# Dispatch logits of a soft mixture: 128 contraction rows plus 64 rows held twice, 5 products for 6

### What does this kernel compute?

```python
xn = _l2norm(x, axis=2)
phin = scale * _l2norm(phi, axis=0)
logits = jnp.einsum('bld,des->bles', xn, phin)
d_w = jax.nn.softmax(logits, axis=-1)
c_w = jax.nn.softmax(logits.reshape(b, l, E * S), axis=-1)
slots = jnp.einsum('bld,bles->besd', xn, d_w)
```

### What was edited?

The 192 features are laid out as 128 partitions (chunk 0) and the last 64 features twice, in partitions 0 to 63 and 64 to 127 (chunk 1). Of the slot matrix `phins` holds: 0 the rounded part of the first 128 features, 1 their rest, 2 the rounded part of the last 64 in the lower half and their rest in the upper half. Against plane 2 a product with the doubled rounded tokens gives hi·hi plus hi·lo at once, and one with the doubled rest of the tokens gives lo·hi (and also lo·lo, which was not computed before). A column group takes 5 products of 128 rows in place of 6 of 96 rows. The loads of `phin` and of the turned tokens become three transfers each; the other operations of the split and of the norm keep their number of columns and get 128 partitions, and the rest of `phins` is made in two operations of 1,024 columns in place of one of 2,048.

```diff
--- before.py
+++ after.py
@@ -623,13 +623,13 @@
             return ctx.enter_context(nc.sbuf_tensor("dsp_" + name, shape, dt))
 
         ident = sb("ident", [128, 128])
-        ones = sb("ones", [DC, DC])
-        phin = sb("phin", [DC, 2, SLOTS])
-        phins = sb("phins", [DC, 2, 2, SLOTS], F32R)
-        scale = sb("scale", [DC, 1])
+        ones = sb("ones", [128, 128])
+        phin = sb("phin", [128, 2, SLOTS])
+        phins = sb("phins", [128, 3, SLOTS], F32R)
+        scale = sb("scale", [128, 1])
         xn = sb("xn", [128, 2, 2, D])
-        xnT = sb("xnT", [DC, 2, 2, N])
-        xnTs = sb("xnTs", [DC, 2, 2, N], F32R)
+        xnT = sb("xnT", [128, 2, 2, N])
+        xnTs = sb("xnTs", [128, 2, 2, N], F32R)
         e = sb("e", [128, 2, 2, SLOTS])
         dw = sb("dw", [128, 2, 2, SLOTS])
         m = sb("m", [128, 2, E0])
@@ -646,8 +646,8 @@
                  "phin_hi xn_hi xn_lo t_in0 t_in1")
         block = ctx.enter_context(nc.Block())
         s_in, t_in = (s["in0"], s["in1"]), (s["t_in0"], s["t_in1"])
-        sq = dw[0:DC, 0, :, :]
-        nrm = dw[0:DC, 1, 0, :]
+        sq = dw[:, 0, :, :]
+        nrm = dw[:, 1, 0, :]
 
         def run(eng, turn):
 
@@ -660,15 +660,21 @@
         @block.sync
         def _(sp):
             sp.dma_start(ident[:, :], t["ident"]).then_inc(s["consts_in"], 16)
-            sp.dma_start(phin[:, :, :], t["ffn_phi"].rearrange("(c p) e s -> p c (e s)", p=DC)).then_inc(s["consts_in"], 16)
-            sp.dma_start(scale[:, :], row_bc(t["ffn_scale"], DC)).then_inc(s["consts_in"], 16)
+            phi = t["ffn_phi"].rearrange("d e s -> d (e s)")
+            sp.dma_start(phin[:, 0, :], phi[0:128, :]).then_inc(s["consts_in"], 16)
+            for half in range(2):
+                sp.dma_start(phin[64 * half:64 * half + 64, 1, :], phi[128:D, :]).then_inc(s["consts_in"], 16)
+            sp.dma_start(scale[:, :], row_bc(t["ffn_scale"], 128)).then_inc(s["consts_in"], 16)
 
             def load(b, u):
                 sp.dma_start(xn[:, u, 0, :], t["xn_dram"][b, NPATCH:N, :]).then_inc(s_in[u], 16)
                 sp.dma_start(xn[0:NPATCH, u, 1, :], t["xn_dram"][b, 0:NPATCH, :]).then_inc(s_in[u], 16)
 
             def load_turned(b, u):
-                sp.dma_start(xnT[:, u, :, :], t["xnT_dram"][b, :, :, :].rearrange("c p n -> p c n")).then_inc(t_in[u], 16)
+                rows = t["xnT_dram"][b, :, :, :].rearrange("c p n -> (c p) n")
+                sp.dma_start(xnT[:, u, 0, :], rows[0:128, :]).then_inc(t_in[u], 16)
+                for half in range(2):
+                    sp.dma_start(xnT[64 * half:64 * half + 64, u, 1, :], rows[128:D, :]).then_inc(t_in[u], 16)
 
             def store(b):
                 sp.wait_ge(s["cwT_out"], 3 * b + 3)
@@ -693,18 +699,20 @@
         def _(dve):
             ch = Chain(dve, s["chain"])
             nc.vector.memset(ones[:, :], 1.0).then_inc(s["ones_ready"], 1)
-            dve.wait_ge(s["consts_in"], 48)
+            dve.wait_ge(s["consts_in"], 80)
             nc.vector.tensor_tensor(sq, phin[:, :, :], phin[:, :, :], ALU.mult).then_inc(s["sq_ready"], 1)
             dve.wait_ge(s["norm_ps"], 1)
 
-            nc.vector.tensor_scalar(nrm, psum[0:DC, 0:2, :].rearrange("p a b -> p (a b)"), 1e-24, None, ALU.max).then_inc(s["norm2"], 1)
+            nc.vector.tensor_scalar(nrm, psum[:, 0:2, :].rearrange("p a b -> p (a b)"), 1e-24, None, ALU.max).then_inc(s["norm2"], 1)
             dve.wait_ge(s["root"], 1)
             ch.link(nc.vector.reciprocal(nrm, nrm))
             ch.link(nc.vector.tensor_scalar(nrm, nrm, scale[:, :], None, ALU.mult))
-            ch.link(nc.vector.tensor_tensor(phin[:, :, :], phin[:, :, :], nrm.unsqueeze(1).to_broadcast([DC, 2, SLOTS]), ALU.mult))
-            nc.vector.tensor_copy(phins[:, 0, :, :], phin[:, :, :]).then_inc(s["phin_hi"], 1)
+            ch.link(nc.vector.tensor_tensor(phin[:, :, :], phin[:, :, :], nrm.unsqueeze(1).to_broadcast([128, 2, SLOTS]), ALU.mult))
+            nc.vector.tensor_copy(phins[:, 0:3:2, :], phin[:, :, :]).then_inc(s["phin_hi"], 1)
             dve.wait_ge(s["phin_hi"], 1)
-            nc.vector.tensor_tensor(phins[:, 1, :, :], phin[:, :, :], phins[:, 0, :, :].bitcast(FP32), ALU.subtract).then_inc(s["phin_ready"], 1)
+            nc.vector.tensor_tensor(phins[:, 1, :], phin[:, 0, :], phins[:, 0, :].bitcast(FP32), ALU.subtract).then_inc(s["phin_ready"], 1)
+            nc.vector.tensor_tensor(phins[64:128, 2, :], phin[64:128, 1, :], phins[64:128, 2, :].bitcast(FP32),
+                                    ALU.subtract).then_inc(s["phin_ready"], 1)
 
             def rest(b, u):
                 dve.wait_ge(s["xn_hi"], b + 1)
@@ -766,7 +774,7 @@
             nc.scalar.activation(nrm, nrm, ACT.Sqrt).then_inc(s["root"], 1)
 
             def round_off(b, u, k):
-                act.wait_ge(t_in[u], 16 * k + 16)
+                act.wait_ge(t_in[u], 48 * k + 48)
                 act.wait_ge(s["logits"], b)
                 nc.scalar.copy(xnTs[:, 0, :, :], xnT[:, u, :, :]).then_inc(s["xn_hi"], 1)
 
@@ -814,10 +822,11 @@
             pe.wait_ge(s["sq_ready"], 1)
             for k in range(2):
                 for c in range(2):
-                    mm = nc.tensor.matmul(psum[0:DC, k, :], ones[:, :], sq[:, c, k * HALF:k * HALF + HALF],
+                    rows = D_ROWS[c]
+                    mm = nc.tensor.matmul(psum[:, k, :], ones[0:rows, :], sq[0:rows, c, k * HALF:k * HALF + HALF],
                                           start=(c == 0), stop=(c == 1))
             mm.then_inc(s["norm_ps"], 1)
-            pe.wait_ge(s["phin_ready"], 1)
+            pe.wait_ge(s["phin_ready"], 2)
 
             def logits(b, u, k):
                 pe.wait_ge(s["xn_lo"], b + 1)
@@ -825,10 +834,10 @@
                 for tile in range(2):
                     at = TILE_AT[tile]
                     for k in range(2):
-                        parts = [(c, xp, fp) for xp, fp in ((0, 1), (1, 0), (0, 0)) for c in range(2)]
+                        parts = ((1, 1, 2), (0, 0, 1), (0, 1, 0), (1, 0, 2), (0, 0, 0))
                         for n, (c, xp, fp) in enumerate(parts):
                             mm = nc.tensor.matmul(psum[:, 2 * tile + k, :], xnTs[:, xp, c, at:at + 128],
-                                                  phins[:, fp, c, k * HALF:k * HALF + HALF], start=(n == 0), stop=(n == len(parts) - 1))
+                                                  phins[:, fp, k * HALF:k * HALF + HALF], start=(n == 0), stop=(n == len(parts) - 1))
                 mm.then_inc(s["logits"], 1)
 
             def slots(b, u, k):
```

### What does the profiler show before the change?

How to read it: one execution, slowest core, us unless ns; L and a number is a source line. 1 busy time by engine, 2 the same in 40 slices (tenths; PEclk the granted TensorE clock), 3 DMA queues, 4 the chain that set the end, 5 groups by cost and what they waited for, 6 DMA issues and landing times. The chain is left out here.

```text
span 2359.9 us, 27091 instructions
## 1 busy us (share of the span) xinstructions
PE 1923.7 (82%) x8466; PEld 1433.1 (61%) x8466; DVE 936.5 (40%) x1920; ACT 611.7 (26%) x995; POOL 350.6 (15%) x496
## 2 busy tenths in 40 slices
PE   3995699999599999997885688888826977699991
PEld 2553355554499999996774466666615655466660
DVE  3653655554122222221334665665512335122222
ACT  1000133332344444441001333433303101012220
POOL 0110011111011111111010111111100001622220
PEclk9876788887699999998887666666657996799995
DMA  4222011111344344443663000000046000111112
GB/s 111 58 66 70 4 44 44 42 44 38 91 127 127 128 128 131 129 130 106 185 194 92 18 14 13 20 13 13 15 128 173 0 3 6 52 30 42 43 39 96
DMA packets 196201, 165.54 MB, mean 70 GB/s; under 512 B 27571, under 2 KB 183487, under 8 KB 196116
## 3 DMA queue, kind: packets, MB, share of 16 engines
q1 hardware_dynamic: 175652, 136.68, 20.5%
q0 software_dynamic: 11424, 20.23, 2.6%
q10 hardware_dynamic: 9072, 7.96, 1.2%
HBM read 115.24 MB, written 51.88 MB: 71 GB/s over the span
## 5 line engine op out<-in xcount | busy, mean ns | idle before, releaser
L1032 PE MATMUL banks<-exp_w,exp_hT 128*128 128x192 f32 x1536 | 254.6, 326 | 0.0
L1032 PEld LDWEIGHTS banks<-exp_w,exp_hT 128*128 128x128 f32 x1536 | 251.2, 190 | 2.4
L1020 PE MATMUL banks<-exp_sls,exp_w1s 128*128 128x512 f32 x960 | 232.4, 400 | 13.9 <-DVE exp_sls L983 13.9
L1020 PEld LDWEIGHTS banks<-exp_sls,exp_w1s 128*128 128x128 f32 x960 | 183.0, 192 | 51.2 <-issue 14.6
L969 ACT ACTIVATE exp_hT<-banks,exp_b1T 128x512 f32<-128x512 f32 x192 | 132.1, 688 | 261.2 <-PE banks L1020 261.2
L830 PE MATMUL banks<-dsp_phins,dsp_xnTs 96*128 96x512 f32 x384 | 135.2, 529 | 21.7 <-DVE dsp_phins L707 16.1
L979 DVE TENSOR_TENSOR exp_w1s<-exp_w,exp_w1s 128x768 fp32r<-128x768 f32 x32 | 30.6, 958 | 304.6 <-ACT exp_w1s L959 304.6
L2453 PE MATMUL banks<-ff_wguT,moe_xsT 96*128 x368 | 130.8, 499 | 14.3 <-ACT moe_xsT L2349 14.0
L843 PE MATMUL banks<-dsp_dw,dsp_xn 128*128 128x512 f32 (+3 forms) x256 | 138.3, 653 | 1.6 <-ACT dsp_cwT L793 1.6
L945 POOL DMA_DIRECT2D eo_dram<-exp_eo x128 | 70.7, 553 | 447.3 <-DVE exp_eo L993 436.6
L830 PEld LDWEIGHTS banks<-dsp_phins,dsp_xnTs 96*128 96x128 f32 x384 | 102.2, 271 | 49.7 <-DVE dsp_phins L707 17.0
(11 more groups left out here) (357 smaller groups left out, 3090.0 us busy)
## 6 DMA issues: line engine op xcount, KB each, us to landing
exp_w<-in_L_ffn_w_dram SPq DMA_DIRECT2D x32, 576.0 KB, 4.4
exp_w<-in_L_ffn_w_dram SPq DMA_DIRECT2D x32, 384.0 KB, 6.0
exp_w<-in_L_ffn_w_dram SPq DMA_DIRECT2D x64, 192.0 KB, 6.7
eo_dram<-exp_eo POOLq DMA_DIRECT2D x128, 96.0 KB, 5.8
cmb_eo<-eo_dram SPq DMA_DIRECT2D x16, 768.0 KB, 6.1
cwT_dram<-dsp_cwT SPq DMA_DIRECT2D x16, 612.0 KB, 4.9
cmb_cw<-cwT_dram SPq DMA_DIRECT2D x16, 612.0 KB, 4.4
cwT_dram<-ffn_blank SPq DMA_DIRECT2D x1, 4508.0 KB, 35.8
```

The source lines that it names most:

```text
L1020: mm = nc.tensor.matmul(psum[:, j, :], w1s[:, wp, 128 * j:128 * j + 128], sls[:, xp, c, :], start=(n == 0), stop=(n == len(parts) - 1))
L1032: mm = nc.tensor.matmul(psum[:, 6 + n, a * D:a * D + D], hT[:, u, j, at:at + 128], w2[:, u, j, :], start=(j == 0), stop=(j == HJ - 1))
```

### How long did it take before?

| what | value |
| --- | --- |
| time, median of 3 runs (lowest to highest) | 2363.63 us (2362.41 to 2378.55) |
| profiled execution, its own time / its span | 2361.55 us / 2359.9 us |
| TensorE busy | 1923.7 us, 82% of the span |
| VectorE / ScalarE / GpSimd busy | 936.5 / 611.7 / 350.6 us |
| logits' products (L830), 384 of them | 135.2 us busy, mean 529 ns |
| TensorE busy from 300 to 540 us | the whole stretch |
| granted TensorE clock, mean of the execution | 0.818 of full speed |
| dispatch, first logits to last transposes | about 259 to 596 us |

### What was predicted before the run?

TensorE was taken to bound the dispatch at 20.1 us a turn. From 2363.6 us, 17 us came off for products and clock and 1 us was added for transfers: 2348 us, range 2334 to 2357 us.

### Faster or slower?

The kernel now needs 0.85% less time.

The changed kernel takes 2344.86 us, median of 7 runs (2342.23 to 2351.08), against 2363.63 us before (2362.41 to 2378.55): ratio 0.9915, 95% interval 0.9897 to 0.9933, 18.8 us less. The profiled execution took 2351.08 us (span 2349.4 us), the slowest of the seven, 10.5 us less than the profiled one of before (2361.55 us, span 2359.9 us).

What follows compares the result with a forecast made beforehand.

Steps and rivals of the forecast that it cites:

- Within 1%: Whole kernel: the measured time lies within 1% of the time before; chance 0.84.
- the start: Before the first norm: two more transfers cost about 0.44 us each to issue, 1 us together.
- Products go off the turn of a bound TensorE: Dispatch logits: four products fewer a turn at 0.227 us save 0.91 us a turn, 14.5 us over 16 samples.
- The clock term: Dispatch turns: clock falls lie differently against a shorter turn, so 1.05 us a turn, 17 us, in place of 14.5 us.
- Rows of contraction cost nothing: Dispatch logits: each product runs over 512 columns and is worth the distance between neighbours, whatever rows it contracts.
- The added transfers have a turn of slack: Dispatch loop: the added transfers for turned tokens have a turn of slack; no cost was counted.
- The danger named: Dispatch slots: half-speed stretch covers 2 us more every turn, costs 1 us, cancels the gain: 2364 us; no separate chance given.

### Why was the prediction right, and where its sum was not?

**Time.** 2348 us was forecast, 2334 to 2357 as the range; 2344.9 us was measured. "Within 1%" was the likeliest case and came true (0.85% faster). The sum behind it was right in its largest term and too small in two others, the clock (a gain) and the start (a cost). These two errors offset each other in part, so that the forecast came within 3.1 us is partly luck.

**The main cause.** TensorE has 64 products of 512 columns fewer in a stage that it bounds, the dispatch: its loop of logits (first logits to last) went from 294.5 to 269.3 us. The four products fewer in a turn are worth 0.23 us each at full clock (measured with the transposes replaced by dense products, where the clock stays up: turns of 16.92 and 15.99 us), so 60 products in 15 turns make 14 us. The rest, some 11 us in that trace, is the granted clock: at half speed (1.2 GHz) for 96.5 us of the loop before and 71.4 us after. Half of that difference, 12.6 us, is the most that it can give back. In second traces of both kernels it was 96.3 and 85.9 us, with one long stretch at half clock in the changed one, and the clock gave back about 3 us. The longer start took back 3.1 us in the first pair of traces and 4.3 us in the second; from the last logits on, 1.9 and 1.3 us were gained. In all, the two traced dispatches lost 24.0 and 14.2 us (368.6 to 344.6 and 367.7 to 353.5), on either side of the 18.8 us between the medians.

**Products go off the turn of a bound TensorE: right.** The forecast took 0.227 us each, 14.5 us in all, from the fast tail of the logits; 0.23 us was measured.

**The clock term was mis-sized.** The forecast allowed 2.5 us for the falls of the clock lying differently (17 in place of 14.5); the two traces give about 11 and about 3 us. It was a guess; what moves the clock is told in the next two points.

**"Rows of contraction cost nothing": true of a product's pace, false of the clock.** Over 96 rows and over 128 the products follow one another every 0.427 us at half clock and every 0.232 to 0.233 us at full clock. But with 32 rows of zeros added to the products of the kernel before, and all six products kept, the time fell to 2340.4 us, ratio 0.9886 (0.9869 to 0.9904), as much as with the whole change. In the new layout with six products, 128 rows took 2342.0 us and 96 of the 128 rows took 2370.3 us. The clock falls between 2.2 us before and 1 us after the first logits product, so on the 3.5 us of transposes or just behind them, and comes back under the logits. In eight traces of the dispatch (four of each width, the last 14 turns of each), all 56 turns with 96-row products had a fall; of the 56 turns with 128-row products 13 had none. How long a fall lasted went by where it began. In these turns, with 96 rows every fall up to 0.14 us after the first product lasted 6.8 us and every one from 0.20 us after it 3.4 us; with 128 rows every fall up to 0.85 us before the first product lasted 6.8 us and every one from 0.78 us before it 3.4 us. So the wider products shorten the half-clock stretch that begins at the same place and, with six of them, let whole turns pass at full clock, 17.2 us each. The weight loads widened together with the products; which of the two keeps the clock up was not tried.

**Two causes that do not add.** The shorter turn moves the falls against the logits, the wider products move the place from which a fall is short. With 96 rows, six to five products brought 2364 to 2343.5 us; at six products, 96 to 128 rows brought 2366 to 2340.4 us; both together gave 2344.9 us. With five products the last 14 turns look alike at either width: 9 falls of 3.4 us and 5 of 6.8 us, against 2 and 12 in the kernel before, and turns of 18.4 and 18.3 us on average (first traces). So beside the shorter turn the wider rows of the change as made brought little: its loop took 269.3 us, that of five products over 96 rows 271.9 us, and the start, longer by 3.1 us, took that back. At 128 rows the removal of a product bought nothing that can be told apart (2342.0 or 2340.4 us with six, 2344.9 and 2346.9 with five): it takes away 14 us of work and loses about as much, since with five products 27 of 28 turns had a fall (the other one began at half clock already), and with six only 15 of 28. Which turn lengths are spared was read from the traces, not worked out; why five products were not spared stays open. Only the zero rows and the new layout were tried as ways to widen.

**The start cost 3.1 us, not 1.** The two more transfers cost the 1 us of the forecast in the first pair of traces (1.05 us later for the first operation on the slot matrix; 2.0 us in the second). Missed were the products of the norm: over 128 columns of ones they took 8.05 us, over 96 columns 6.38 us. The wider block of ones was in the diff.

**"The added transfers have a turn of slack": wrong, without effect.** In the kernel before, the load of a sample's turned tokens was issued only about 6 us ahead of its rounding (4.8 to 6.7 us), not a turn; with three transfers the rounding in 8 turns waited for the load last, 0.7 us past the end of the logits at 401.6 us. VectorE needs the rounded part only 3.8 us later, so nothing came of it.

**The danger named, a shorter turn that moves the half-speed stretch over every turn's slots and cancels the gain, did not come.** In the last 14 turns of the changed kernel the falls begin at most 1.7 us ahead of the logits, on the transposes, and the slots take 8.2 us at full clock in all but the last turn (15.6 us there, in the kernel before as well) and one other, whose reason stays open: the second trace has a stretch at half clock, 20.5 us long, over the first slots (13.4 us in place of 8.2), once in the launch. Its traced dispatch took 353.5 us against 344.6. The Trainium skill, TensorE: Matmul & The Clock Gate, section "Part 1: The HAM clock gate (the "warmup" mystery)", says that the block that watches TensorE and sets its clock runs freely and does not start anew with the kernel, so that the number of slow products changes from run to run; these two traces agree with it, and so do the 228 us ahead of the dispatch, granted 0.84 in one trace and 0.75 in another of the same code.

### What carries over to other kernels?

Where TensorE is the bound and its granted clock is not 1.00, price a change twice: by the products it removes at the full-clock distance (here 0.23 us for 512 columns), and by what it does to the clock, because wider products can be worth as much as fewer ones (here 26 us for rows of zeros alone). Before rewriting operands to save products, try the cheap version: fill the contraction up to 128 rows with zeros and see whether the clock rises. Cut both traces at the same marks before comparing them, as unchanged stages moved by 10 us here, and take a second trace when the explanation hangs on the clock.

### What did the runs show of the hardware that was not expected?

Rows of zeros raise the granted clock: 0.93 over 300 to 540 us with 128 rows of which 32 are zeros, against 0.84 with 96 rows and the same data and number of products. TensorE was busy the whole of both stretches, so its busy share tells nothing of this. Apart from a few long ones near the start of the loop (10 to 20 us), the stretches at half clock inside the loop lasted either 3.4 or 6.8 us, and a shift of under 0.1 us in where a fall began against the logits was enough to go from one to the other (6.8 us at 0.14 us after the first product, 3.4 us at 0.20 us, over 96 rows).
